# Routing each token through its two experts only, by tables in device memory, in a fused attention and mixture-of-experts layer

## The chip, the cores and the metric

The kernel runs on one core of a Trainium2 chip. The metric is the time of one execution on the device in microseconds (us), the median of several runs. The engines are PE (TensorE, matmuls), DVE (VectorE), ACT (ScalarE), POOL (GpSimd) and SP (SyncE). SP issues the plain DMAs, POOL the indirect ones, whose rows are chosen by a list of indices. Each engine runs its own instruction stream in order and waits on semaphores.

## The reference

The input x has 16 batches of 512 tokens with 128 features. Block-sparse attention comes first, then a feed-forward layer with 4 experts, each 128 to 512 to 128, of which every token uses the two with the highest router logits:

```python
x = x + _L0_attn_ref(_layernorm(x), qkv_w, proj_w, proj_b)
x = x + _L0_ffn_ref(_layernorm(x), w1, b1, w2, b2, wr, br)
# inside the second:
logits = xf @ wr + br
topk_vals, topk_idx = jax.lax.top_k(logits, K)          # K = 2 of E = 4
gates = jax.nn.softmax(topk_vals, axis=-1)
h = gelu(einsum('nd,edh->enh', xf, w1) + b1[:, None, :])
y = einsum('enh,ehd->end', h, w2) + b2[:, None, :]
c_sum = (gelu(b1) @ w2 + b2).sum(over experts)
out = einsum('nk,nkd->nd', gates, y_sel - c_sel + c_sum)
```

The attention splits the 512 keys into 8 blocks of 64. Each query block sees its own block and one selected block, by the means of q and k.

## The kernel before

Batches are software-pipelined. In iteration b of the main loop PE, DVE and ACT do the attention of batch b in eight steps, m = 0 to 7, one query block each; between these they prepare batch b + 1 (layer norm, q, k, v, selection of blocks) and finish the expert layer of batch b - 2. After the eight steps comes the **up phase**: 16 products of w1 with the normed tokens of batch b - 1.

One step m is a chain over three engines. PE turns the row maxima (`row_max`, L306), DVE reduces them to `nmax` (L592), PE adds the shift to the scores (`shift`, L313) and makes the scores of the next step (`scores`, L290), DVE takes the block maxima (`rmax`, L583), and the next `row_max` follows. ACT exponentiates (L820) and PE forms the weighted values (`weighted`, L324). The order on each engine is written out by hand.

The expert layer computes all 4 experts for all 512 tokens. `c_up` (L242 to L244) makes one 128x512 block of a hidden layer from three float32r matmuls of 512 columns, 16 per batch, and ACT applies Gelu (L854). `c_down` (L381) makes the output of one expert for 128 tokens by four float32 matmuls of 128 columns; the profile lists each of these as two instructions. There are 16 such groups of four per batch, two to a step m. DVE adds each result, times its gate, to the residual `x2` (L678), and adds the constant terms of the 4 experts (`mcols`, L667). `xn2hi` and `xn2lo` are the two parts of the normed tokens. The gate of an expert that was not chosen is zero.

The selection of blocks for batch b + 1 is a chain over DMAs. DVE computes `index` at m = 6 (L574), POOL gathers 128 rows of 6 KB (L920, `selected<-kv_table`), SP writes them back in another order (L995, `kv_chosen<-selected`) and reads them (L1002, `kv<-kv_chosen`), and the first `scores` of batch b + 1 waits for that; PE comes to it late in the up phase, after the 13th product. SP's queue also holds 32 copies per batch of q into a block-diagonal form (L990, `qdiag<-qpair`), the load of x and the store of the result.

Of the kernel before, what the change touches and what calls it, by code (L numbers as in the profile page):

```python
# [34 lines left out]
UP_SPREAD = 3 * C + 1  # L35

# [25 lines left out]
def layer(nc, x, wqkv_t, wproj_t, proj_b, w1, b1_t, w2, b2, wr, br, ident, head_sum,  # L62
          head_one, block_rank, row_mine, row_base, expert_before, expert_rows, own_block, head_mask,
          query_rows, key_rows, out):
    with ExitStack() as ctx:
# [6 lines left out]
        def sem(name):  # L72
            return ctx.enter_context(nc.semaphore(name))

        wqkv = sb("wqkv", [P, 3 * D])
# [24 lines left out]
        xs = [sb(f"xs{i}", [P, T, D]) for i in range(NX)]  # L100
# [11 lines left out]
        stage = [sb(f"stage{i}", [P, M, BS, 3], F32R) for i in range(2)]  # L112
# [30 lines left out]
        xn2hi, xn2lo = sb("xn2hi", [P, N], F32R), sb("xn2lo", [P, N], F32R)  # L143
# [7 lines left out]
        gate = [sb(f"gate{i}", [P, T, E]) for i in range(2)]  # L151
        mcols = sb("mcols", [P, E, D])
# [18 lines left out]
        chosen = [nc.dram_tensor(f"kv_chosen{b}", [H * M, HD * ROW], F32, kind="Internal").ap() for b in range(B)]  # L171

# [8 lines left out]
        x_in = [sem(f"x_in{i}") for i in range(NX)]  # L181
        table_out = [sem(f"table_out{i}") for i in range(2)]
# [16 lines left out]
        mean2_done, rstd2_done, xn2_done, split_hi, split_lo = (  # L199
            sem(n) for n in ("mean2_done", "rstd2_done", "xn2_done", "split_hi", "split_lo"))  # L200
# [17 lines left out]
        def times(b, ring):  # L218
# [4 lines left out]
        second = [(hsum, head_sum), (rank, block_rank), (mine_of, row_mine), (rbase, row_base), (hone32, head_one), (wproj, wproj_t)]  # L223
# [3 lines left out]
                 (hmask, head_mask), (qrows, query_rows), (krows, key_rows)]  # L227
# [9 lines left out]
        def down_list(b):  # L237
            return [(b, e, k) for e in range(E) for k in range(T)]

        def tensor(pe):  # L240
# [108 lines left out]
            def c_route(b, tiles):  # L349
                if tiles[0] == 0:  # L350
                    was = bank_a.next("route", b)
                    pe.wait_ge(bank_a.free, was)
                for k in tiles:
                    ins = pe.matmul(a_ps[:, k * E:(k + 1) * E], xn2T[:, k * P:(k + 1) * P], wrs[:], start=True, stop=True)
                if tiles[-1] == T - 1:
                    ins.then_inc(bank_a.full, 1)

            def c_up(b, k):
                e, c, i = k // C, k % C, up_bank(k)
                if k == 0:  # L360
                    pe.wait_ge(split_hi, b + 1)
                    pe.wait_ge(split_lo, b + 1)
                    if b == 0:
                        pe.wait_ge(w1_split, E)
# [7 lines left out]
                exact(up_ps[i], hi, lo, xn2hi[:], xn2lo[:]).then_inc(up_full, 1)  # L372

            def c_down(b, e, k, bank="y"):
                of, dst = banks[bank]
                was = of.next("down", b, e, k)
                pe.wait_ge(gelued, UPS * b + C * (e + 1))
                if was:
                    pe.wait_ge(of.free, was)
                for c in range(C):  # L380
                    ins = pe.matmul(dst[:, k * P:(k + 1) * P], hid[:, e * C + c, k * P:(k + 1) * P],  # L381
                                    w2s[:, e * C + c, :], start=(c == 0), stop=(c == C - 1))
# [971 lines left out]
```

## Time and profile before

| | |
|---|---|
| median of 3 runs | 1014.56 us (1013.66 to 1014.57) |
| the profiled execution: time | 1014.5 us |
| the profiled execution: span | 1012.5 us |
| PE busy | 927.7 us (92%) |
| DVE busy | 622.4 us (61%) |
| ACT busy | 461.4 us (46%) |
| POOL busy | 110.8 us (11%) |
| mean granted PE clock | 0.954 of full speed |

Busy time is the time in which an engine has an instruction under way. The profiled execution takes 2.0 us more than its span, which is counted from the first to the last event on the engines. The span has three parts: about 99 us until iteration 1 begins, the iterations 1 to 15, and a tail after the last iteration.

### The profile page before, as it was taken

The numbers are of one execution on the slowest core, as the hardware profiler recorded it, in microseconds if no ns is written. First come the engines' busy times: TensorE is split into PE (matmuls) and PEld (weight loads), VectorE is DVE, ScalarE is ACT, GpSimd is POOL, SyncE is SP. The second block draws the span as 40 slices with busy tenths as digits, with TensorE's granted clock in tenths as the row PEclk, the third lists the DMA queues.
The fourth block names the chain that finished last, engine by engine and source line by source line (L and its number), as shares of the span: only waits on it lengthen the run. The fifth ranks groups of instructions, "written<-read, shape, count | busy, mean of one in ns | idle before, by whom it ended". The sixth has DMA issues, their size and how long they took to land.

```text
span 1012.5 us, 27589 instructions
## 1 busy us (share of the span) xinstructions
PE 927.7 (92%) x11035; PEld 747.4 (74%) x11035; DVE 622.4 (61%) x1971; ACT 461.4 (46%) x740; POOL 110.8 (11%) x126
## 2 busy tenths in 40 slices
PE   3583889999999999999999999999999999999996
PEld 2362667777787777777787777778787878778896
DVE  6362656757576675747576675757576675755542
ACT  1131345273635436363644537363544637363541
POOL 3210101010010001010010101011010101000000
PEclk8685679999999999999999999999999999999999
DMA  7324051332505042241505133240604133150000
GB/s 213 108 69 120 3 154 34 108 93 61 140 7 172 24 134 67 74 126 31 170 6 149 48 118 82 72 128 8 182 15 148 51 86 114 51 140 2 12 1 24
DMA packets 87259, 84.63 MB, mean 84 GB/s; under 512 B 7492, under 2 KB 81864, under 8 KB 87112
## 3 DMA queue, kind: packets, MB, share of 16 engines
q1 hardware_dynamic: 84824, 70.24, 25.1%
q0 software_dynamic: 2304, 12.58, 3.4%
q8 instruction: 90, 1.47, 0.6%
q14 instruction: 41, 0.34, 0.1%
HBM read 32.47 MB, written 29.36 MB: 61 GB/s over the span
## 4 chain that ended last, share of the span: by engine, by line
PE 69%; DVE 16%; issue 5%; ACT 5%; SPq 3%; DMA 2%; POOL 0%; DVEq 0%; POOLq 0%
PE y_ps L381 21%; PE s_ps L290 8%; PE o_ps L324 6%; PE s_ps L313 5%; PE s_ps L242 5%; DVE rmax L583 5%; PE s_ps L244 4%; ACT hid L854 4%; PE s_ps L243 4%; DVE x L667 3%; SPq L990 3%; PE o_ps L331 2%; PE v_ps L299 2%; PE a_ps L251 2%; PE v_ps L306 2%
## 5 line engine op out<-in xcount | busy, mean ns | idle before, releaser
L381 PE MATMUL y_ps<-w2s,hid 128*128 128x128 f32 x1920 | 270.4, 284 | 0.7
L381 PEld LDWEIGHTS y_ps<-w2s,hid 128*128 128x128 f32 x1920 | 233.5, 192 | 31.0 <-issue 19.9
L820 ACT ACTIVATE prob<-s_ps 128x1024 f32<-128x1024 f32 x128 | 131.2, 1025 | 205.9 <-PE s_ps L313 205.6
L583 DVE TRANSPOSE_TENSOR_REDUCE rmax<-s_ps 128x16 bf16<-128x512 f32 x256 | 167.6, 693 | 93.1 <-PE s_ps L290 91.9
L854 ACT ACTIVATE hid<-s_ps,b1s 128x512 f32<-128x512 f32 x256 | 170.8, 688 | 32.1 <-PE s_ps L244 31.5
L290 PE MATMUL s_ps<-qdiag,kv 64*128 64x512 f32 x768 | 137.6, 465 | 20.5 <-DMA kv<-kv_chosen 20.5
L678 DVE SCALAR_TENSOR_TENSOR x<-y_ps,gate,x 128x128 f32<-128x128 f32 x240 | 81.5, 340 | 88.9 <-PE y_ps L381 87.1
L813 ACT COPY vaug<-v_ps 128x128 f32<-128x128 f32 x128 | 34.0, 266 | 207.7 <-PE v_ps L299 205.8
L290 PEld LDWEIGHTS s_ps<-qdiag,kv 64*128 64x128 f32 x768 | 86.1, 256 | 36.3 <-issue 28.7
L242 PE MATMUL s_ps<-xn2hi,w1hi 128*128 128x512 f32 x256 | 109.2, 426 | 1.7
L244 PE MATMUL s_ps<-xn2hi,w1lo 128*128 128x512 f32 x256 | 101.0, 395 | 0.0
L243 PE MATMUL s_ps<-xn2lo,w1hi 128*128 128x512 f32 x256 | 100.6, 393 | 0.0
L592 DVE TENSOR_REDUCE nmax<-v_ps 16x64 bf16<-16x256 bf16 x128 | 52.5, 410 | 70.2 <-PE v_ps L306 68.0
L324 PE MATMUL o_ps<-prob,vaug 128*32 128x64 f32 x4096 | 87.7, 228 | 5.0 <-DVE att L602 3.0
L313 PE MATMUL s_ps<-nmax,hone 16*128 16x64 bf16 x2048 | 84.5, 192 | 5.3 <-DVE nmax L592 5.0
L324 PEld LDWEIGHTS o_ps<-prob,vaug 128*32 128x32 f32 x4096 | 67.2, 113 | 28.0 <-issue 22.4
L313 PEld LDWEIGHTS s_ps<-nmax,hone 16*128 16x128 bf16 x2048 | 69.0, 95 | 22.0 <-DVE nmax L592 7.4
L667 DVE SCALAR_TENSOR_TENSOR x<-mcols,gate,x 128x128 f32<-128x128 f32 x256 | 69.7, 346 | 0.0
L242 PEld LDWEIGHTS s_ps<-xn2hi,w1hi 128*128 128x128 f32 x256 | 50.0, 195 | 17.0 <-ACT hid L854 8.8
L299 PE MATMUL v_ps<-idn,kv 128*128 128x128 f32 x128 | 42.1, 329 | 16.2 <-DVE x L611 10.6
L244 PEld LDWEIGHTS s_ps<-xn2hi,w1lo 128*128 128x128 f32 x256 | 48.3, 189 | 10.9
L828 ACT COPY oT<-o_ps 128x512 f32<-128x512 f32 x64 | 37.5, 585 | 40.4 <-PE o_ps L324 40.0
(128 smaller groups left out, 1012.3 us busy)
## 6 DMA issues: line engine op xcount, KB each, us to landing
kv_table<-stage SPq DMA_DIRECT2D x16, 768.0 KB, 3.9
kv<-stage SPq DMA_DIRECT2D x16, 768.0 KB
kv_chosen<-selected SPq DMA_DIRECT2D x16, 768.0 KB, 5.2
kv<-kv_chosen SPq DMA_DIRECT2D x16, 768.0 KB, 4.9
qdiag<-qpair SPq DMA_DIRECT2D x512, 16.0 KB
xs<-in_x SPq DMA_DIRECT2D x16, 256.0 KB, 2.8
out_x<-x SPq DMA_DIRECT2D x16, 256.0 KB, 2.3
hid<-in_w SPq DMA_DIRECT2D x1, 1024.0 KB
```

Of the source, the lines that this page charges most:

```text
L242: pe.matmul(dst, left_hi, right_hi, start=True, stop=False)
L243: pe.matmul(dst, left_hi, right_lo, start=False, stop=False)
L244: return pe.matmul(dst, left_lo, right_hi, start=False, stop=True)
L290: ins = pe.matmul(s_ps[i][:, half * N:(half + 1) * N].rearrange("p (h s) -> p h s", s=BS), keys, queries, start=n == 0, stop=False, skip_g ...
L313: ins = pe.matmul(s_ps[i][:, h * BS:(h + 1) * BS], hone[:, h, :], nmax[i][:], start=False, stop=True, skip_group_check=True)
L324: ins = pe.matmul(o_ps[32 * (h % HQ):32 * (h % HQ) + VW, h // HQ, i * BS:(i + 1) * BS], vaug[i][:, h, :], prob[i][:, h, :], start=True, st ...
L381: ins = pe.matmul(dst[:, k * P:(k + 1) * P], hid[:, e * C + c, k * P:(k + 1) * P], w2s[:, e * C + c, :], start=(c == 0), stop=(c == C - 1))
L583: v.tensor_reduce(rmax[m % 2][:, half * 8:(half + 1) * 8, :], s_ps[m % 2][:, half * N:(half + 1) * N].rearrange("p (a c) -> p a c", c=32), ...
L667: v.scalar_tensor_tensor(x2[i][:, k, :], mcols[:, e, :], gate[b % 2][:, k, e:e + 1], x2[i][:, k, :], ALU.mult, ALU.add).then_inc(added, 1)
L678: v.scalar_tensor_tensor(x2[i][:, k, :], src[:, k * P:(k + 1) * P], gate[b % 2][:, k, e:e + 1], x2[i][:, k, :], ALU.mult, ALU.add).then_in ...
L820: act.activation(prob[m % 2][:].rearrange("p h s -> p (h s)"), s_ps[m % 2][:], ACT.Exp, scale=SCALE).then_inc(exped, 1)
L854: act.activation(hid[:, k, :], up_ps[up_bank(k)], ACT.Gelu, bias=b1s[:, k:k + 1]).then_inc(gelued, 1)
```

## The change

Every token now goes only through its two experts. For each batch, each expert gets `CAP` = 352 slots, 1408 in all, and the expert matmuls run over an expert's 352 slots instead of 512 tokens. What is done, in the order of one batch:

- DVE ranks the logits (`c_picks`) and PE counts by four small matmuls how many earlier tokens chose each expert (`c_place`); DVE makes from the counts the slot number of both choices of each token (`slot`). Surplus tokens would go to spare rows, and a count over 352 would send the whole call to the general path at the end of the kernel.
- POOL scatters the 512 normed rows to `xn2_table` in device memory by 8 indirect DMAs of 128 rows of 512 bytes (`c_scatter`).
- SP loads the 1408 rows back (`load_slots`, 704 KB). PE turns them in three rounds of 4, 4 and 3 tiles (`c_slots`), and in each round ACT copies the high part and DVE forms the low part.
- `c_up` has 352 columns. `c_down` now has w2 as the stationary operand and 352 columns, four matmuls per expert, so its output has features on the partitions: ACT adds the constant term as a bias (`mT`), PE turns the result back in three rounds (`c_rows`), ACT copies it, and SP stores 704 KB to `y_table` (`store_slots`).
- POOL gathers each token's two result rows by 8 indirect DMAs (`c_take`), and DVE adds them with their gates (`c_combine`, 8 instructions). The 16 additions of L678 and the 16 of L667 are gone.

The results of a batch are combined one iteration later than before. To make room in memory, `xs` and `stage` have one buffer instead of two, and some constants lie inside `hid`. The core of the diff:

```diff
-                exact(up_ps[i], hi, lo, xn2hi[:], xn2lo[:]).then_inc(up_full, 1)
+                exact(up_ps[i][:, 0:CAP], hi, lo, xshi[:, of_expert(e)], xslo[:, of_expert(e)]).then_inc(up_full, 1)
+            def c_down(b, e, c):
+                if c == 0:
+                    was = bank_y.next("down", b, e)
+                    pe.wait_ge(gelued, UPS * b + C * (e + 1))
+                    pe.wait_ge(bank_y.free, was)
+                ins = pe.matmul(y_ps[:, 0:CAP], w2s[:, e * C + c, :], hid[:, e * C + c, :], start=c == 0, stop=c == C - 1)
+            def c_slots(b, r):
+                was = bank_a.next("slots", b, r)
+                if r == 0:
+                    pe.wait_ge(slots_in, 16 * (b + 1))
+                pe.wait_ge(bank_a.free, was)
+                for i, n in enumerate(tiles_of(r)):
+                    ins = pe.transpose(a_ps[:, i * P:(i + 1) * P], xslot[:, n, :], idn[:])
+            def c_scatter(b):
...
+                for k in range(TOP):
+                    for t in range(T):
+                        g.indirect_dma_start(
+                            out=xn2_table[b % 2][:, :],
+                            out_offset=bass.IndirectOffsetOnAxis(ap=slot[b % NG][:, k, t:t + 1], axis=0),
+                            in_=xn2[:, t, :], in_offset=None).then_inc(scattered, 16)
+            def c_take(b):
+                g.wait_ge(y_stored, 16 * (b + 1))
...
+                        g.indirect_dma_start(
+                            out=ytop[:, k, t, :], out_offset=None, in_=y_table[b % 2][:, :],
+                            in_offset=bass.IndirectOffsetOnAxis(ap=slot[b % NG][:, k, t:t + 1], axis=0)).then_inc(y_taken, 16)
+            def load_slots(b):        # SP
+                s.wait_ge(scattered, 16 * TOP * T * (b + 1))
...
+                s.dma_start(xslot[:], xn2_table[b % 2][0:SLOTS, :].rearrange("(n p) d -> p n d", p=P)).then_inc(slots_in, 16)
+            def store_slots(b):
+                s.wait_ge(bank_y.free, bank_y.at["rows", b, ROUNDS - 1])
...
+                s.dma_start(y_table[b % 2][0:SLOTS, :].rearrange("(n p) d -> p n d", p=P), yslot[:]).then_inc(y_stored, 16)
```

**POOL, one iteration of the steady part.** Before, from the layer norm of batch b + 1 to the gather of selected keys:

```order
L902 TENSOR_SCALAR veps<-mv 128x4
L904 TENSOR_TENSOR rstd<-veps,neg_half 128x4
L911 TENSOR_TENSOR xpb<-xs,projb 128x512
L926 TENSOR_TENSOR xn2lo<-xn2T,xn2hi 128x512
L920 DMA selected<-kv_table,index 128x1536
```

and with the change:

```order
L1034 TENSOR_SCALAR veps<-mv 128x4
L1036 TENSOR_TENSOR rstd<-veps,neg_half 128x4
L1075 DMA ytop<-y_table,slot 128x128 x8
L1043 TENSOR_TENSOR xpb<-xs,projb 128x512
L1064 DMA xn_table<-xn,slot 2048x128 x8
L1052 DMA selected<-kv_table,index 128x1536
```

Eight gathers (of batch b - 3) and eight scatters (of batch b - 1) now stand ahead of the gather of the selected keys.

**SP, one iteration.** With the change, from the store of the key table (at m = 4) to the load of the next x; the `qdiag` copies between these rows number 12 after the load of the slots, 5 before and 7 after the read of `kv_chosen`:

```order
L1128 DMA kv_table<-stage 128x8x192
L1132 DMA kv<-stage 128x8x192
L1169 DMA xslot<-xn_table 128x11x128
...
L1149 DMA kv_chosen<-selected 16x8x1536
...
L1156 DMA kv<-kv_chosen 128x8x192
...
L1179 DMA out_x<-x 128x4x128
L1175 DMA y_table<-yslot 128x11x128
L1118 DMA xs<-in_x 128x4x128
```

The load of the slots, which waits for the scatters, stands ahead of 12 of the q copies and of the write of `kv_chosen`; the store of the results stands at the end of the iteration.

**PE, the start of the up phase.** With the change:

```order
L378 MATMUL v_ps<-wproj,attT 128x128
L411 MATMUL a_ps<-idn,xslot 128x128 x4
L277 MATMUL s_ps<-xshi,w1hi 128x352
L278 MATMUL s_ps<-xslo,w1hi 128x352
L279 MATMUL s_ps<-xshi,w1lo 128x352
L411 MATMUL a_ps<-idn,xslot 128x128 x4
L277 MATMUL s_ps<-xshi,w1hi 128x352
L278 MATMUL s_ps<-xslo,w1hi 128x352
L279 MATMUL s_ps<-xshi,w1lo 128x352
L366 MATMUL o_ps<-idn,oT 128x128 x4
```

Before, the three matmuls of each product followed each other without the rounds of transposes (L411), which now stand before the first, after the first and after the third product.

## Rows read from the trace of the kernel before

**Rows 1.** The profile page: busy time, share of the span, instructions.
```profile
PE 927.7 (92%) x11035; PEld 747.4 (74%) x11035; DVE 622.4 (61%) x1971; ACT 461.4 (46%) x740; POOL 110.8 (11%) x126
```

**Rows 2.** Busy time by window, one batch: engines, granted clock, DMA share.
```profile
564.00:621.60 57.60, 56.08 (x688) 45.48 (x687) 37.99 (x122) 28.55 (x47) 6.16 (x7) 1.00 0.31 89
```

**Rows 3.** POOL's indirect gathers by time: start, duration, idle before.
```profile
21.62 2.31 POOL L920 DMA_INDIRECT selected<-kv_table,index  x1 [14.06 <-DMA kv_table<-stage]
...
486.74 1.10 POOL L920 DMA_INDIRECT selected<-kv_table,index  x1 [14.73 <-DVE index L574]
544.33 1.10 POOL L920 DMA_INDIRECT selected<-kv_table,index  x1 [14.73 <-DVE index L574]
```

**Rows 4.** Groups of PE instructions: count, busy us, mean ns, idle before.
```profile
L381 PE MATMUL y_ps<-w2s,hid 128*128 128x128 f32 x1920 | 270.4, 284 | 0.7
...
L331 PE MATMUL o_ps<-idn,oT 128*128 128x128 f32 x256 | 41.2, 285 | 0.0
```

**Rows 5.** PE in order of time, one up phase and its end.
```profile
492.80 0.48 PE L242 MATMUL s_ps<-xn2hi,w1hi 128*128 128x512 f32 x1
...
498.50 0.40 PE L242 MATMUL s_ps<-xn2hi,w1hi 128*128 128x512 f32 x1
...
499.19 0.40 PE L242 MATMUL s_ps<-xn2hi,w1hi 128*128 128x512 f32 x1
...
503.77 1.03 PE L290 MATMUL s_ps<-qdiag,kv 64*128 64x512 f32 x6
...
506.41 0.28 PE L306 MATMUL v_ps<-idn,rmax 128*16 128x128 bf16 x2
```

**Rows 6.** DVE in order of time: nmax of m = 0, 2, 6.
```profile
506.73 0.41 DVE L592 TENSOR_REDUCE nmax<-v_ps 16x64 bf16<-16x256 bf16 x1 [0.58 <-PE v_ps L306]
...
517.56 0.69 DVE L528 TENSOR_TENSOR xnlo<-a_ps,xnhi 128x512 fp32r<-128x512 f32 x1 [0.20 <-ACT xnhi L798]
518.17 0.40 DVE L592 TENSOR_REDUCE nmax<-v_ps 16x64 bf16<-16x256 bf16 x1
...
540.70 0.41 DVE L592 TENSOR_REDUCE nmax<-v_ps 16x64 bf16<-16x256 bf16 x1
```

**Rows 7.** SP's queue in order of time, one batch.
```profile
480.28 6.77 SPq L990 DMA_DIRECT2D qdiag<-qpair  x8
...
487.63 2.91 SPq L990 DMA_DIRECT2D qdiag<-qpair  x4
492.00 0.58 SPq L995 DMA_DIRECT2D kv_chosen<-selected  x1
492.62 5.24 SPq L990 DMA_DIRECT2D qdiag<-qpair  x5
497.97 0.38 SPq L1002 DMA_DIRECT2D kv<-kv_chosen  x1
```

**Rows 8.** DMA issues: size, median us from issue to landing.
```profile
kv<-kv_chosen SPq DMA_DIRECT2D x16, 768.0 KB, 4.9
...
idn<-in_ident SPq DMA_DIRECT2D x1, 64.0 KB, 2.4
```

**Rows 9.** DVE's four-part layer norm of x, at two places.
```profile
47.68 3.52 DVE L513 TENSOR_SCALAR xn<-xs,mv,rstd 128x128 f32<-128x128 f32 x4
...
513.51 1.11 DVE L513 TENSOR_SCALAR xn<-xs,mv,rstd 128x128 f32<-128x128 f32 x4
```

**Rows 10.** Busy time by window in iteration 1; the clock is third from the end.
```profile
128.00:132.00 4.00, 2.93 (x61) 2.08 (x59) 3.08 (x11) 1.13 (x2) 0.00 (x0) 1.00 0.09 16
...
136.00:140.00 4.00, 4.00 (x32) 2.93 (x28) 2.58 (x10) 1.61 (x2) 1.10 (x1) 0.50 0.69 165
```

**Rows 11.** The tail: PE's first and DVE's last work on the last batch.
```profile
963.32 0.60 PE L251 MATMUL a_ps<-idn,xn 128*128 128x128 f32 x4
...
1004.77 0.35 DVE L678 SCALAR_TENSOR_TENSOR x<-v_ps,gate,x 128x128 f32<-128x128 f32 x1 [0.54 <-PE v_ps L381]
```

More of the change, by code:

```diff
@@ L99, in layer @@
         NX, N2 = 2, 4
-        xs = [sb(f"xs{i}", [P, T, D]) for i in range(NX)]
+        xs = sb("xs", [P, T, D])
         xpb = [sb(f"xpb{i}", [P, T, D]) for i in range(NX)]
@@ L347, in c_columns, with c_route @@
                 columns(b, "xn2T", xn2)
[L349 to L353, printed above, removed]
-                    ins = pe.matmul(a_ps[:, k * E:(k + 1) * E], xn2T[:, k * P:(k + 1) * P], wrs[:], start=True, stop=True)
-                if tiles[-1] == T - 1:
-                    ins.then_inc(bank_a.full, 1)
+            def c_route(b):
+                was = bank_a.next("route", b)
+                pe.wait_ge(bank_a.free, was)
+                for k in range(T):
+                    ins = pe.matmul(a_ps[:, k * E:(k + 1) * E], xn2T[:, k * P:(k + 1) * P], wrs[:], start=True, stop=True)
+                ins.then_inc(bank_a.full, 1)
@@ new lines, in c_place @@
+            def c_place(b):
+                was = bank_a.next("place", b)
+                pe.wait_ge(picked, b + 1)
+                pe.wait_ge(bank_a.free, was)
+                if b == 0:
+                    pe.wait_ge(dve_set, LOWER)
+                pe.matmul(a_ps[:, 0:T * E], lower[:], picked_by[:].rearrange("p t e -> p (t e)"),
+                          start=True, stop=False, skip_group_check=True)
+                for k in range(T - 1):
+                    ins = pe.matmul(a_ps[:, (k + 1) * E:T * E].rearrange("p (t e) -> p t e", e=E), ones[:],
+                                    picked_by[:, k:k + 1, :].broadcast_to([P, T - 1 - k, E]),
+                                    start=False, stop=k == T - 2, skip_group_check=True)
+                ins.then_inc(bank_a.full, 1)
@@ L401, in expert_constants @@
                 ins.then_inc(bank_a.full, 1)
+                was = bank_a.next("bias_turned", 0)
+                pe.wait_ge(bank_a.free, was)
+                pe.matmul(a_ps[:, 0:E], mexp[:], idn[0:E, 0:E], start=True, stop=True).then_inc(bank_a.full, 1)
             def begin(b):
@@ L425, in tensor @@
                         weighted(b, m - 1)
-                    if down:
-                        c_down(*down.pop(0))
+                    if b >= 2:
+                        if half == 0 and e >= 2:
+                            c_rows(b - 2, e - 2)
+                        else:
+                            c_down(b - 2, e, 2 * half)
                     shift(b, m)
@@ L440, in tensor @@
                         o_rows(b, (m - 2) // 2)
-                    if down:
-                        c_down(*down.pop(0))
+                    if b >= 2:
+                        if half == 0 and e >= 2:
+                            c_down(b - 2, e, 0)
+                        c_down(b - 2, e, 2 * half + 1)
                     if m + 1 < M:
@@ new lines, in c_combine @@
+            def c_combine(b, k, tiles):
+                if k == 0 and tiles[0] == 0:
+                    v.wait_ge(y_taken, 16 * TOP * T * (b + 1))
+                    v.wait_ge(dve_step, gated[b])
+                for t in tiles:
+                    if k == 1:
+                        v.wait_ge(added, TOP * T * b + t + 1)
+                    v.scalar_tensor_tensor(x2[b % N2][:, t, :], ytop[:, k, t, :], gate[b % NG][:, k, t:t + 1], x2[b % N2][:, t, :],
+                                           ALU.mult, ALU.add).then_inc(added, 1)
@@ L881, in scalar @@
                             a_v(b + 1)
+                    if b >= 2 and m % 2:
+                        c_down(b - 2, m // 2)
                 o_copy(b, T - 1)
+                if b >= 1:
+                    c_slots(b - 1, 0)
                 for k in range(UPS):
@@ L1072, in layer @@
                 turns.add("gelu", e, c)
-        for e in range(E):
             turns.add("down", e)
```

510 lines of the change are left out of this document (309 added, 201 removed).

## The prediction

> **What bounds the kernel now.** First the page [rows 1]: PE is busy for 92% of the span, DVE for 61%, POOL for 11%. Then one batch of the steady part by windows [rows 2]: PE 56.1 of 57.6 us at full clock. POOL's gathers give the period: from 486.74 to 544.33, 57.6 us [rows 3]. Iterations 2 to 15 have this length, so PE's instruction stream bounds 14 x 57.6 = 806 of the 1012.5 us. The sum below is made on the profiled execution's 1014.5 us, which equals the median.
>
> **What leaves PE.** A group of `c_down` costs 270.4 / 240 = 1.13 us (1920 recorded instructions, eight to a group) [rows 4]; 16 of them are 18.0 us per batch. Per recorded instruction of 128 columns that is 141 ns. No row shows float32 with 352 columns. Bounds: if columns cost nothing, 141 ns; if all of it is columns, 388 ns. I take 320 ns, since one product of three 512-column matmuls takes 0.69 us (498.50 to 499.19) [rows 5], 0.45 ns per column for a one-instruction format, so about 0.9 for float32 and a small fixed part. New `c_down`: 16 x 2 x 0.32 = 10.3 us, a gain of 7.7. `c_up`: 0.69 x 352/512 = 0.475 with no fixed part, say 0.48, times 16: a gain of 3.3. New are 22 transposes at 41.2/256 = 0.16 us [rows 4], 3.5 us, and some 0.3 us of counting matmuls. Net on PE: 7.2 us per batch, to 50.4. That would be the period if PE could still be fed without waits.
>
> **What the steps allow.** It can't quite. The time from `nmax` of one step to the next is a chain PE - DVE - PE. From m = 0 to m = 2 it is 11.4 us, from m = 2 to m = 6 22.5 [rows 6]. In steps 0 and 1 the two groups of `c_down` lie beside DVE's work on the layer norm, the logits and `xnlo`; without them DVE becomes the late one, since the slot picks are added to it, and `xnlo` and `nmax` queue behind them. I count a gain of 0.7 + 0.6 us there, 0.3 in step 2 (gates and `c_place` are some twelve small DVE instructions), 1.2, 0.85, 1.3 and 0.95 in steps 3 to 6, where DVE no longer waits for a `c_down` between `nmax` and its next work, and none in step 7, which waits for the exponential. Sum 5.9 us of the 7.7.
>
> The up phase takes 13.6 us (492.80 to 506.41) [rows 5]. It gives 3.3, and pays 11 + 3 transposes (2.2 us) and the round trips of `c_slots`: PE turns, ACT copies, DVE subtracts in about 0.7 us (as in `xnlo`) [rows 6], then PE may go on. The first stands openly ahead of the first product, some 1.3 us. The second lies behind ACT's change of tables and the first Gelu, and PE reaches the third round before it is done: another 1.3. Together the up phase is 1.5 us longer than before. So by PE, DVE and ACT the period is 57.6 - 5.9 + 1.5 = 53.2 us.
>
> **The DMA circle.** The new work hangs on a circle that closes once per batch: take, scatter, load slots, then SP's queue, store, next take. Its length:
> - 8 gathers and 8 scatters on POOL at c each, with the 1.3 us of `xpb` between, and 2.4 us for the last scatter to land (the 64 KB load took 2.4 [rows 8]).
> - SP: 0.4 us to issue the load, then 8 + 4 copies of q, 7.3 + 2.9 us. Copies x4 took 2.91, the rest 6.77 to 7.75 for eight [rows 7].
> - From `kv_chosen` to the end of `kv<-kv_chosen`'s issue 6.3 us (492.00 to 498.35), then 7 copies at 0.73, 5.1 us, and two stores, 0.8.
> - 5.2 us until the 704 KB of results have landed; the 768 KB read took 4.9 [rows 8].
> Sum: 31.7 + 16c. With c = 1.10, the duration of the steady gathers of the same 128 rows [rows 3], plus 0.05 between two, it is 50.1 us, under 53.2, so it is hidden. It has 3 us to spare.
>
> The selection of keys is the other use of that queue. Its gather to `scores` takes 17 us now and PE arrives 0.9 us after the data [rows 3, 5, 7]. The scatters end about when SP has issued the key tables, so the load costs SP 1 us, and PE comes to `scores` 1.6 us later in the up phase than now. Hidden too, barely.
>
> For DVE and POOL getting in each other's way I add 0.5 us per batch (see the third rival). Period: 53.7.
>
> **Ends.** In iterations 0 and 1 nothing of `c_down` existed, so they only pay: slots, picks, longer constants, 3.5 us. The tail: now 49.2 us from the last turn of xn to the end of the span [rows 11], PE busy nearly throughout. After, it is a chain that nothing covers: route, picks and slots 8.4 us, 8 scatters 9.2, landing 2.4, load of slots 5, then four rounds of up and down (27) with the openly standing copies, store 5, 8 takes 9.2, landing 2.4, combine 2.2, and the 7.4 us that follow DVE's last addition now (1005.1 to 1012.5). That is 78 to 80 us: 31 more than before. Whatever the steady part gives, 34.5 us of it are lost at the ends.
>
> **Sum.** 1014.5 + 34.5 - 14 x (57.6 - 53.7) = 1014.5 + 34.5 - 54.6 = 994.4 us, 2% faster. The even point is a period of 55.1 us.
>
> **Rival 1, slower: POOL's indirect DMAs.** They decide once the circle passes 55.1, which is at c = 1.46 us. For more than 1.10: the first gather took 2.31 [rows 3], and there has never been a second one right behind a first. Against: 15 gathers at 1.10 with 6 KB rows, and the new rows are twelve times smaller. At c = 1.7 the period is 58.9 and the time 1067; at 2.31 it would be 68.7 and 1204. PE would then wait at `scores` for `kv<-kv_chosen` and DVE at `c_combine`.
>
> **Rival 2, slower: the clock.** PE had full clock in 128 to 132 us of iteration 1, with 2.93 of 4 us busy, and half of it at 136 to 140 [rows 10]; iteration 1 is the same loop without `c_down`. Steady batches are denser (some 50 of 53.7 us busy, by the sum), so I expect full clock, but the round trips of the up phase and the waits in steps 1 and 2 are gaps. If half of each batch ran at half clock, matmuls that now fill some 20 us would take up to 20 us more; DVE covers much of it. With 4 to 5 us per batch left the period is 58 and the time 1055.
>
> **Rival 3, even: DVE and POOL share a path.** The four parts of the layer norm of x took 3.52 us when POOL worked all through, 1.11 otherwise [rows 9], and the gather of 2.31 us began while DVE was in its start-up copies. In the new loop POOL is at indirect DMAs for 18 us per batch, from steps 0 to 5, where DVE's chain has just become the late one. The layer norm's 2.4 us and 0.1 to 0.2 us on each of the ten small instructions with two inputs make some 2 to 4 us on steps 0 to 4: period 55.2 to 57.2, time 1015 to 1043.
>
> The Trainium skill (SBUF — State Buffer, "Who interferes with whom") says that a DVE copy or tensor_scalar in a 2-port mode and a POOL instruction exclude each other for the whole instruction, and that DMAs issued by POOL starve meanwhile; an instruction of DVE with two SBUF inputs is held up as well by POOL's reads. By it each of the sixteen DMAs can hold DVE for its 1.1 us: with the four layer-norm parts alone that would be 4.4 us per batch, a period of 57.6 and 1049 us. The rows above agree that there is such a conflict; no row has an indirect DMA beside such a DVE instruction in the steady part.
>
> **Rival 4, faster:** float32 columns cost less than I take and the steps find other work: the period is the circle's 50.1 to 51, time 944 to 957.
>
> **Chances.** My forecast (period 52 to 55.5, time 970 to 1019) 0.47, of which 0.40 faster; rival 1 0.20, nearly all slower; rival 2 0.13; rival 3 0.12, a third of it within or under even; rival 4 0.08. Faster by over 0.2% (2 us, about what a measurement of this kernel tells from no change): 0.40 + 0.08 + 0.04 + 0.03 of rival 1 = 0.55. Within it 0.05, slower 0.40. The range reaches from rival 4's slower end to rival 1 at c = 1.7: 955 to 1065. The likeliest case's own range is 970 to 1019.
>
> **What the profile of the changed kernel would show.** Steps right: `c_down`'s instructions at 0.32 us of pace; the first round of `c_slots` with an idle PE of 1 to 1.5 us ahead of the first product; POOL's L1064 and L1075 at 1.1 us each, one behind the other; no wait of `scores` for a DMA; gathers of selected keys 53 to 54 us apart; a tail of about 80 us with PE idle at the scatters and at the takes. Wrong: gaps of several us at `scores` with `kv` as releaser (rival 1), a granted clock under 1.00 in steady windows (rival 2), L594 at well over 0.35 us each (rival 3).

## The result, and the profile of the changed kernel

The changed kernel is slower: 1036.4 us median of 4 runs (1033.5 to 1042.5) against 1014.4 us before, a ratio of 1.023 (95% interval 1.018 to 1.028). The profiled execution is the longest of the four, 1042.5 us with a span of 1039.5, so a few us of what follows are its own.

The page of the changed kernel (busy time and share of the span, then the chain that ended last, then groups: busy, mean ns | idle before, releaser):

```profile
PE 866.1 (83%) x9917; PEld 630.3 (61%) x9917; DVE 565.1 (54%) x1785; ACT 496.1 (48%) x901; POOL 338.1 (33%) x366
...
PE 52%; SPq 14%; DVE 11%; DMA 9%; issue 7%; ACT 4%; POOL 2%; POOLq 0%; ACTq 0%; DVEq 0%
...
L434 PE MATMUL y_ps<-hid,w2s 128*128 128x352 f32 x512 | 202.0, 493 | 13.7 <-ACT yT L946 8.2
L325 PE MATMUL s_ps<-qdiag,kv 64*128 64x512 f32 x768 | 139.6, 470 | 27.2 <-DMA kv<-kv_chosen 25.7
L1064 POOL DMA_INDIRECT xn_table<-xn,slot x128 | 124.0, 969 | 101.9 <-DVE slot L761 64.5
```

The row of `scores` in the page of the kernel before:

```profile
L290 PE MATMUL s_ps<-qdiag,kv 64*128 64x512 f32 x768 | 137.6, 465 | 20.5 <-DMA kv<-kv_chosen 20.5
```

PE lost 62 us of work against [rows 1] and the program got longer: PE now waits. `c_down` is busy for 202.0/512 = 0.395 us per recorded instruction. The 20.5 us for which `scores` waited for `kv<-kv_chosen` before are two waits, which end by 94 us. In the changed kernel two such waits are 15.3 of the 25.7 us; the other 10.4 us are nine waits in the steady part (L325), and these are new.

DVE in order of time, `nmax` of m = 0 in iterations 2 and 15:

```profile
165.70 0.41 DVE L673 TENSOR_REDUCE nmax<-v_ps 16x64 bf16<-16x256 bf16 x1 [0.37 <-PE v_ps L341]
...
903.20 0.41 DVE L673 TENSOR_REDUCE nmax<-v_ps 16x64 bf16<-16x256 bf16 x1 [0.37 <-PE v_ps L341]
```

Before, these two stand at 161.06 and 910.16. So the program divides in three. Up to iteration 2 it is 4.6 us late; the 13 periods take 737.5 us in place of 749.1, 56.7 each and not 57.6; and from 903.20 to the end of the span it takes 136.3 us in place of 102.3. 4.6 - 11.6 + 34.0 = 27.0 us, the difference of the spans. The ends cost what they cost; the steady part pays back too little.

The distances between successive `nmax`, as means over iterations 3 to 14, show where. "Up" is from m = 7 to the next m = 0. All kernels of this study are in the table, and the experiments below refer to it.

| kernel | m=0 | 1 | 2 | 3 | 4 | 5 | 6 | up | period |
|---|---|---|---|---|---|---|---|---|---|
| before | 5.42 | 6.02 | 5.06 | 5.45 | 6.76 | 5.27 | 6.14 | 17.51 | 57.62 |
| changed | 5.36 | 5.83 | 6.11 | 5.11 | 6.03 | 4.32 | 5.14 | 18.87 | 56.77 |
| e1 place early | 5.46 | 5.82 | 5.98 | 5.02 | 5.75 | 4.32 | 5.13 | 18.98 | 56.46 |
| e2 one row DMA | 5.36 | 5.85 | 6.06 | 4.78 | 5.75 | 4.32 | 5.14 | 18.99 | 56.24 |
| e3 before, less down | 4.66 | 5.35 | 4.77 | 4.79 | 6.30 | 4.82 | 5.69 | 17.79 | 54.18 |
| e4 last dense | 5.35 | 5.82 | 6.09 | 5.06 | 5.82 | 4.32 | 5.13 | 18.92 | 56.52 |
| e5 place split | 5.48 | 5.83 | 5.64 | 4.76 | 5.82 | 4.32 | 5.13 | 18.81 | 55.79 |
| e6 put early | 5.39 | 5.84 | 6.23 | 5.14 | 6.11 | 4.32 | 5.13 | 18.91 | 57.07 |
| e7 combined | 5.34 | 5.85 | 6.68 | 5.97 | 5.86 | 4.32 | 5.14 | 18.59 | 57.75 |
| e8 split, dense | 5.34 | 5.82 | 5.64 | 4.81 | 5.79 | 4.32 | 5.13 | 18.91 | 55.77 |
| e9 small load | 5.34 | 5.82 | 6.02 | 5.03 | 5.85 | 4.32 | 5.13 | 17.94 | 55.46 |
| e10 half down | 4.92 | 5.97 | 6.27 | 5.75 | 5.72 | 4.11 | 5.05 | 19.27 | 57.07 |
| e11 load later | 5.34 | 5.83 | 5.61 | 4.82 | 5.78 | 4.33 | 5.13 | 22.33 | 59.17 |

The changed kernel gains 2.2 us in steps 0 to 6 where 5.9 were forecast, and loses 1.4 in the up phase where 1.5 were. The missing gain is at the front: steps 0 to 3 were to give 2.8 us and lost 0.5, steps 4 to 6 gave 2.7 of 3.1. The loop of e4 is the same as the changed kernel's up to the last batch, and its period is 56.52 us, so two profiles of the same loop differ by 0.25 us per period.

Step 2 is 1.05 us longer than before. The timeline of PE and DVE there, from `nmax` of m = 2 to that of m = 3:

```profile
632.01 0.40 DVE L673 TENSOR_REDUCE nmax<-v_ps 16x64 bf16<-16x256 bf16 x1
...
634.24 1.31 DVE L664 TRANSPOSE_TENSOR_REDUCE rmax<-s_ps 128x16 bf16<-128x512 f32 x2 [0.87 <-PE s_ps L325]
...
635.36 0.21 PE L400 MATMUL a_ps<-picked_by,ones 128*128 128x12 bf16 x3
...
636.11 0.16 DVE L753 TENSOR_REDUCE full<-a_ps 128x1 f32<-128x16 f32 x1
...
636.32 0.50 PE L277 MATMUL a_ps<-xnhi,wqkvhi 128*128 128x512 f32 x1 [0.75 <-DVE full L753]
...
637.22 0.65 PE L359 MATMUL o_ps<-prob,vaug 128*32 128x64 f32 x32
...
638.07 0.41 DVE L673 TENSOR_REDUCE nmax<-v_ps 16x64 bf16<-16x256 bf16 x1 [1.03 <-PE v_ps L341]
```

The counts use PSUM bank a, and the projection of q comes next in that bank. DVE reads the counts only after `rmax` and `att`; PE stands for 0.75 us, and `weighted` (L359) and the transposes for `nmax` are queued behind. Step 1 has a wait of the same kind, which the kernel before has not: the transposes of the next batch's `xn` use bank a, and DVE reads the logits from it only after `rmax`. In the steady part:

```profile
517.63 0.63 PE L286 MATMUL a_ps<-idn,xn 128*128 128x128 f32 x4 [0.65 <-DVE logit L713]
```

The waits for `full` sum to 11.3 us over the program, those for `logit` to 9.6, in 14 places each.

What a series of `c_down` instructions costs, one behind the other, can be read from rows at full clock. The kernel before (x8) and e3 (x4), 128 columns:

```profile
506.62 1.16 PE L381 MATMUL y_ps<-w2s,hid 128*128 128x128 f32 x8
...
596.24 0.71 PE L382 MATMUL y_ps<-w2s,hid 128*128 128x128 f32 x4
```

and the changed kernel in a step (x2) and in the tail, 352 columns:

```profile
508.43 0.86 PE L434 MATMUL y_ps<-hid,w2s 128*128 128x352 f32 x2
...
925.77 1.42 PE L434 MATMUL y_ps<-hid,w2s 128*128 128x352 f32 x4
...
962.01 2.60 PE L434 MATMUL y_ps<-hid,w2s 128*128 128x352 f32 x8 [0.77 <-ACT yslot L955]
```

The four further instructions add (1.16 - 0.71)/4 = 0.11 us each and (2.60 - 1.42)/4 = 0.295 us each; about 0.25 us per series remain, whatever its length. So a column costs nearly the same in both, 0.88 and 0.84 ns, and there are fewer; the part per series stayed. PE is busy with `c_down` for 18.1 us of a batch before (218.67 to 276.29) and 12.9 us with the change (508.53 to 564.94): 5.2 us less.

The up phase by windows of 2 us (the granted clock is third from the end):

```profile
328.40:330.40 2.00, 2.00 (x14) 2.00 (x13) 0.55 (x5) 2.00 (x6) 1.24 (x2) 1.00 0.84 270
330.40:332.40 2.00, 1.07 (x6) 0.49 (x4) 1.12 (x4) 1.47 (x3) 0.03 (x1) 1.00 0.53 155
332.40:334.40 2.00, 0.90 (x4) 0.86 (x6) 0.00 (x0) 0.00 (x0) 0.00 (x0) 0.71 0.58 151
334.40:336.40 2.00, 2.00 (x9) 1.35 (x7) 1.24 (x2) 0.27 (x1) 0.00 (x0) 0.50 0.98 290
```

and PE there in order of time:

```profile
331.31 0.32 PE L279 MATMUL s_ps<-xshi,w1lo 128*128 128x352 f32 x1
333.50 1.65 PE L325 MATMUL s_ps<-qdiag,kv 64*128 64x512 f32 x6 [1.87 <-DMA kv<-kv_chosen]
```

PE waits 1.87 us for the selected keys, the granted clock falls to 0.50 (1.2 of 2.4 GHz), and `scores` takes 1.65 us in place of 1.03 [rows 5]. Of the 13 periods eight have a mean clock of 1.00 and last 56.4 us on average, five lie at 0.97 to 0.99 and last 57.3. So the clock adds some 0.35 us per period. This is a rough figure: the batches at full clock differ by more than a microsecond among themselves (55.73 to 56.99). The kernel before has 1.00 in the windows of its steady part [rows 2].

### The profile page after: what moved, and what is told of

Its sections match the earlier page's. It is cut to its first block, busy times and chain, and to the rows that moved or that the text cites. A ratio compares the mean times of both kernels' runs of the same rounds, so it can differ in the third digit from the quotient of the medians.

```text
span 1039.5 us, 25295 instructions
## 1 busy us (share of the span) xinstructions
PE 866.1 (83%) x9917; PEld 630.3 (61%) x9917; DVE 565.1 (54%) x1785; ACT 496.1 (48%) x901; POOL 338.1 (33%) x366
## 4 chain that ended last, share of the span: by engine, by line
PE 52%; SPq 14%; DVE 11%; DMA 9%; issue 7%; ACT 4%; POOL 2%; POOLq 0%; ACTq 0%; DVEq 0%
SPq L1144 11%; PE y_ps L434 11%; PE s_ps L325 11%; PE s_ps L348 6%; DMA kv<-kv_chosen 6%; DVE rmax L664 5%; PE o_ps L359 5%; PE s_ps L277 2%; PE v_ps L341 2%; PE o_ps L366 2%; PE a_ps L277 1%; PE v_ps L378 1%; PE s_ps L279 1%; PE s_ps L278 1%; PE a_ps L411 1%
## 5 line engine op out<-in xcount | busy, mean ns | idle before, releaser
L434 PE MATMUL y_ps<-hid,w2s 128*128 128x352 f32 x512 | 202.0, 493 | 13.7 <-ACT yT L946 8.2
L325 PE MATMUL s_ps<-qdiag,kv 64*128 64x512 f32 x768 | 139.6, 470 | 27.2 <-DMA kv<-kv_chosen 25.7
L1064 POOL DMA_INDIRECT xn_table<-xn,slot x128 | 124.0, 969 | 101.9 <-DVE slot L761 64.5
L935 ACT ACTIVATE hid<-s_ps,b1s 128x352 f32<-128x352 f32 x256 | 134.9, 559 | 30.5 <-PE s_ps L279 28.8
L1075 POOL DMA_INDIRECT ytop<-y_table,slot x128 | 123.6, 965 | 71.3 <-issue 33.7
L277 PE MATMUL s_ps<-xshi,w1hi 128*128 128x352 f32 x256 | 98.8, 386 | 27.9 <-DVE xslo L709 25.1
L434 PEld LDWEIGHTS y_ps<-hid,w2s 128*128 128x128 f32 x512 | 81.7, 190 | 55.7 <-issue 35.6
L325 PEld LDWEIGHTS s_ps<-qdiag,kv 64*128 64x128 f32 x768 | 87.2, 258 | 42.3 <-issue 33.9
L359 PE MATMUL o_ps<-prob,vaug 128*32 128x64 f32 x4096 | 88.6, 229 | 5.9 <-ACT prob L904 5.2
L359 PEld LDWEIGHTS o_ps<-prob,vaug 128*32 128x32 f32 x4096 | 67.5, 113 | 37.4 <-issue 22.7
L278 PE MATMUL s_ps<-xslo,w1hi 128*128 128x352 f32 x256 | 85.4, 334 | 0.0
L279 PE MATMUL s_ps<-xshi,w1lo 128*128 128x352 f32 x256 | 85.4, 334 | 0.0
L709 DVE TENSOR_TENSOR xslo<-a_ps,xshi 128x512 fp32r<-128x512 f32 (+1 forms) x48 | 31.1, 647 | 84.6 <-ACT xshi L942 84.6
L277 PEld LDWEIGHTS s_ps<-xshi,w1hi 128*128 128x128 f32 x256 | 52.1, 204 | 38.0 <-DVE xslo L709 29.9
```

Of the source, the lines that this page charges most:

```text
L277: pe.matmul(dst, left_hi, right_hi, start=True, stop=False)
L278: pe.matmul(dst, left_hi, right_lo, start=False, stop=False)
L325: ins = pe.matmul(s_ps[i][:, half * N:(half + 1) * N].rearrange("p (h s) -> p h s", s=BS), keys, queries, start=n == 0, stop=False, skip_g ...
L359: ins = pe.matmul(o_ps[32 * (h % HQ):32 * (h % HQ) + VW, h // HQ, i * BS:(i + 1) * BS], vaug[i][:, h, :], prob[i][:, h, :], start=True, st ...
L434: ins = pe.matmul(y_ps[:, 0:CAP], w2s[:, e * C + c, :], hid[:, e * C + c, :], start=c == 0, stop=c == C - 1)
L935: act.activation(hid[:, k, :], up_ps[up_bank(k)][:, 0:CAP], ACT.Gelu, bias=b1s[:, k:k + 1]).then_inc(gelued, 1)
```

## The experiments

**What PE's relief is worth.** Two kernels leave out part of `c_down` and change nothing else.

e3, the kernel before:

```diff
+                last = 2 if k < 3 else 3
-                for c in range(C):
+                for c in range(last):
```

> The kernel before, with 28 of the 64 matmuls of c_down left out in each batch (products over two or three of the four parts of the hidden layer), so PE is relieved of 28 x 0.281 = 7.9 us per batch in steps 0 to 7 and nothing of the routing is added. By the recorded prediction (the steps let 5.9 of 7.7 us through): period 57.6 - 6.0, plus some 12 us in the tail where PE is busy throughout, time about 915 to 925. Theory C (even without the routing the steps are bound by the chain PE - DVE - PE, and only about 2 to 3 us of the relief come through): 960 to 975.

Measured: 957.8 us, ratio 0.941 (0.936 to 0.945), 2 us below the fast end of theory C and over 30 above the recorded prediction. The table shows 40.12 - 36.38 = 3.7 us of gain in steps 0 to 6. The 7.9 us of the expectation share out the cost per series as well; by the trace PE's busy time with `c_down` falls from 18.1 to 11.8 us per batch, so 3.7 of 6.3 us came through, 59%. I had counted 5.9 of 7.7, 77%. Steps 0 to 2 gave 1.7 us, what the forecast has for them (1.6); steps 3 to 6 gave 2.0 of 4.3. Two batches by window:

```profile
217.58:271.02 53.44, 50.23 (x632) 39.32 (x632) 37.88 (x122) 28.59 (x47) 6.16 (x7) 1.00 0.33 95
...
324.90:379.60 54.70, 51.68 (x632) 40.66 (x633) 37.88 (x123) 28.84 (x47) 6.16 (x7) 0.97 0.33 93
```

Where PE is relieved from 56.1 to 50.2 us, five of the 13 batches get a mean clock of 0.97 and last 54.7 us, against 53.9 for the mean of the eight at full clock, with nothing of the routing in the kernel. One of those eight lasts 54.90, with a wait of 1.38 us for the selected keys.

e10, the changed kernel:

```diff
+                if c in (1, 2):
+                    return
                 ins = pe.matmul(y_ps[:, 0:CAP], w2s[:, e * C + c, :], hid[:, e * C + c, :], start=c == 0, stop=c == C - 1)
```

> Leaves out two of the four parts of c_down's product in every batch (16 recorded instructions at 0.395 us, 6.3 us of PE per batch), one product in each step; all else as in the changed kernel. If the steps give back what PE is relieved of at the rate that I had recorded (0.75): period down by 4.7, with 4 us in the tail about 967. Theory C (the steps are bound by the chain PE - DVE - PE, and give back under 0.4): period down by 1 to 2.5, time 997 to 1018.

Measured: 1042.6 us, ratio 1.030 (1.026 to 1.034), slower than both theories allow. It is 6 us above the changed kernel's median, but the two intervals just overlap, so that it is slower than that kernel is likely and not certain. Three batches by window:

```profile
166.89:221.57 54.68, 46.33 (x602) 34.45 (x602) 32.18 (x102) 30.64 (x57) 12.62 (x14) 1.00 0.42 118
729.57:786.69 57.12, 47.79 (x602) 35.38 (x603) 34.17 (x111) 30.60 (x57) 20.46 (x22) 0.97 0.51 141
786.69:847.64 60.95, 53.48 (x602) 38.91 (x603) 36.22 (x111) 30.88 (x57) 20.28 (x22) 0.86 0.42 117
```

At full clock the steps 0 to 6 of the batch at 221.57 sum to 36.4 us, the shortest of the changed kernel to 37.2: 0.8 us of gain for the 5.5 that PE does less in these seven steps. So PE's amount of work is hardly what sets a step any more. Ten of the 13 batches have a mean clock below 1.00 (five in the changed kernel), and the slower ones give up the gain. The batch at 0.86 is 60.95 us long though PE has 6.3 us less to do, but not by the clock alone. In its step 2 an instruction of DVE that takes 0.2 us elsewhere ends with POOL's `xpb`, which runs beside it from 799.8 to 801.1:

```profile
799.14 1.97 DVE L747 TENSOR_TENSOR gate<-gtop,gsum 128x8 f32<-128x8 f32 x1
```

Two of the 13 batches, at 671.34 and 786.69, have such a hold. The others below full clock have none.

**Step 2.** e1 makes the counts earlier:

```diff
+                    if b >= 1 and m == 2:
+                        c_place(b - 1)
                     shift(b, m)
...
-                        gated[b - 1] = c_gates(b - 1)
+                        c_place(b - 1)
```

> Nothing is left out; c_place is moved ahead of the shift of step 2 on PE and ahead of c_gates on DVE, so that bank a is free before PE reaches the projection of q. Theory A (the wait of the projection of q for DVE's read of the counts is what step 2 loses, 11.3 us over the program as bank a's wait): step 2 goes from 6.1 back to about 5.1 us and the time falls by 10 to 14 us, to 1022 to 1026. Rival (DVE itself is late in steps 1 and 2 and the order only moves the wait): step 2 stays near 6 or step 3 takes it over, the time stays within 4 us of 1036.

Measured: 1034.5 us, ratio 1.021 (1.017 to 1.025); step 2 stays at 5.98. The timeline of that place:

```profile
686.27 1.60 DVE L761 TENSOR_SCALAR slot<-slotf 128x8 uint32<-128x8 f32 x1
686.56 1.28 POOL L1043 TENSOR_TENSOR xpb<-xs,projb 128x512 f32<-128x512 f32 x1
...
687.79 1.30 DVE L664 TRANSPOSE_TENSOR_REDUCE rmax<-s_ps 128x16 bf16<-128x512 f32 x2
```

`slot`, which takes 0.17 us elsewhere, now begins just ahead of POOL's `xpb`, ends with it, and holds back `rmax` by 1.4 us. The time is what the rival had forecast, and its reason too: the new order only moves the wait, from PE to DVE. What bank a costs was still to be measured. e5 leaves only the three reads of the bank at the early place:

```diff
-                        gated[b - 1] = c_gates(b - 1)
+                        where = c_place(b - 1)
...
-                        c_place(b - 1)
+                        c_slot_of(b - 1, where)
+                        gated[b - 1] = c_gates(b - 1)
```

> Nothing is left out. As in the first try the counts are made ahead of the shift of step 2, but DVE does only the three reads of bank a there and leaves the other four instructions of c_place (slot among them, which took 1.60 us beside POOL's xpb and held back rmax) for after o_rows. Theory A (the wait of the projection of q is what step 2 loses): step 2 goes from 6.04 to 5.0 to 5.2 us, the period falls by 0.8 to 1.0, time 1022 to 1026. Rival (another wait of the same size stands behind it, such as the turn of yT or weighted for o_ps): step 2 stays above 5.7, time within 4 us of 1035.

Measured: 1026.9 us, ratio 1.014 (1.011 to 1.017), 9.5 us less than the changed kernel. The period falls by 1.0 as expected, 0.47 of it in step 2 (6.11 to 5.64), 0.35 in step 3 (5.11 to 4.76) and 0.21 in step 4; against e4's loop it falls by 0.7, and 9.5 us over 13 periods are 0.7 too. So the counts in bank a cost 0.7 to 1.0 us per period. Theory A stands for the size; it has not brought step 2 back to 5.06, and 5.64 is just under the 5.7 of the rival.

**POOL and the DMA queue.** e2 leaves one scatter and one take:

```diff
-                for k in range(TOP):
-                    for t in range(T):
+                for k in range(1):
+                    for t in range(1):
                         g.indirect_dma_start(
```

> Leaves out 7 of the 8 scatters and 7 of the 8 takes of each batch (the rows of the other tokens are not moved); all else is as in the changed kernel. By the recorded prediction (the DMA circle is hidden) only the tail gets shorter, by 14 x 1.26 = 17.6 us, and the period stays at 56.8: about 1018. Theory B (the scatters hold back SP's load and with it the copies of q and the put of the selected keys, so that scores waits for kv): the waits of scores for kv (25.7 us over the program) vanish as well, the period falls by 1.5 to 2.5 us, time 983 to 997.

Measured: 1020.7 us, ratio 1.006 (1.004 to 1.009), 15.7 less than the changed kernel. The stretch from `nmax` of iteration 15 to the end falls from 136.3 to 123.7 us; the period falls by 0.5 (by 0.3 against e4) and the waits of `scores` for `kv` are still 27.7 us. POOL's sixteen DMAs are hidden in the steady part, as forecast; theory B falls.

e9 leaves the scatters and reads almost nothing back:

```diff
-                s.dma_start(xslot[:], xn2_table[b % 2][0:SLOTS, :]
+                s.dma_start(xslot[:, 0:1, :], xn2_table[b % 2][0:P, :]
```

> Leaves out ten of the eleven tiles of the load of slots (64 KB are read in place of 704, the rest of the experts' input is zero); all else as in the changed kernel. Theory F (the load of slots shares the 16 DMA engines with the key tables and with the gather, all of them busy at 0.99 from 482 to 490, and slows the copies of q and the gather's landing): kv<-stage issues in 1.7 us in place of 2.3, the put comes 5.3 us behind the gather in place of 7.3, the waits of scores for kv go from 25.7 to under 8 us and the up phase from 18.9 to 17.7 to 18.2; with the 5 us that the tail saves, 1015 to 1024. Rival G (the wait of scores is one of SP's queue, by the number of its entries): only the tail's 5 us are saved, 1029 to 1032.

Measured: 1020.6 us, ratio 1.005 (1.003 to 1.007). SP's queue of the changed kernel:

```profile
481.47 2.24 SPq L1132 DMA_DIRECT2D kv<-stage  x1
483.81 0.66 SPq L1169 DMA_DIRECT2D xslot<-xn_table  x1
484.51 10.31 SPq L1144 DMA_DIRECT2D qdiag<-qpair  x12
494.87 0.58 SPq L1149 DMA_DIRECT2D kv_chosen<-selected  x1
```

and of e9:

```profile
523.21 0.67 SPq L1134 DMA_DIRECT2D kv<-stage  x1
525.70 0.46 SPq L1172 DMA_DIRECT2D xslot<-xn_table  x1
526.20 9.77 SPq L1146 DMA_DIRECT2D qdiag<-qpair  x12
536.02 0.58 SPq L1151 DMA_DIRECT2D kv_chosen<-selected  x1
```

The gathers stood at 487.61 and 529.35, so the put came 7.26 us behind it, and 6.67 in e9. Over the last 14 gathers the distance is 7.1 us on average in the changed kernel, 6.3 in e9 and 5.5 before. (The 2.24 and 0.67 us of `kv<-stage` are not the load's doing: values from 0.67 to over 2.2 us stand in the traces of all three kernels.) In e9 the waits of `scores` for `kv` fall from 25.7 to 15.0 us, of which 14.8 are the two of the start; the steady part keeps 0.24 of its 10.4 us, and the up phase falls from 18.87 to 17.94. Rival G falls: without the bytes, the same entries in the queue do far less harm. The put moved by 0.9 us and not by the 2 of theory F, so the size of F was wrong; that the load's traffic makes the keys late is shown.

e6 puts the keys earlier, past four copies of q:

```diff
-                    place_q(b + 1, 1, range(4))
                     put_selected(b + 1)
-                    place_q(b + 1, 1, range(4, 9))
+                    place_q(b + 1, 1, range(6))
                     take_selected(b + 1)
-                    place_q(b + 1, 1, range(9, H))
+                    place_q(b + 1, 1, range(6, H))
```

> Nothing is left out; SP puts the selected keys four copies of q earlier and takes them three copies earlier. Theory D (in the up phase scores waits for kv, since SP's queue is late with the put: 1.6 us by the longer issue of kv<-stage and 0.66 by the load of slots): the put moves from 7.3 to about 4 us behind the gather, the waits of scores for kv (25.7 us) vanish, the up phase goes from 18.9 to 17.8 to 18.2 us and the batches at 0.97 of the clock get fewer: period down by 0.8 to 1.2, time 1019 to 1025. Rival (the up phase is set by the round trips of c_slots and the products, and PE would wait there anyway): up phase above 18.5, time 1031 to 1036.

Measured: 1046.6 us, ratio 1.031 (1.029 to 1.032), a miss on both sides: the up phase is unchanged and steps 2 to 4 got longer by 0.2 us together. e7 adds e5's order and e4's tail to it:

> Nothing is left out; the split counts, the earlier put and the dense last batch together. If the three add up (1.0 and 1.0 us per period over 13 to 14 periods, 32 us in the tail): 976 to 985, which is 3 to 4% under the kernel before. If the two edits of the steady part turn out as their rivals say: 1000 to 1005.

Measured: 1020.8 us, ratio 1.005 (1.003 to 1.008), slower than either sum. SP, POOL and DVE in order of time in e7:

```profile
593.07 6.87 SPq L1200 DMA_DIRECT2D qdiag<-qpair  x8
603.24 0.58 SPq L1205 DMA_DIRECT2D kv_chosen<-selected  x1
609.97 0.38 SPq L1212 DMA_DIRECT2D kv<-kv_chosen  x1
617.69 0.44 SPq L1235 DMA_DIRECT2D out_x<-x  x1
618.23 0.45 SPq L1231 DMA_DIRECT2D y_table<-yslot  x1
```

```profile
596.24 0.97 POOL L1109 DMA_INDIRECT selected<-kv_table,index  x1 [9.76 <-DVE index L671]
...
622.90 1.10 POOL L1132 DMA_INDIRECT ytop<-y_table,slot  x1 [1.83 <-DMA y_table<-yslot]
...
632.89 1.29 POOL L1100 TENSOR_TENSOR xpb<-xs,projb 128x512 f32<-128x512 f32 x1
```

```profile
633.15 1.08 DVE L774 TENSOR_TENSOR place<-place,spare 128x16 f32<-128x16 f32 x1
```

SP had been free since 599.94, and the put still came 7.0 us behind the gather: it now waits for the gather's data, which lands beside the load of slots and the key tables. And the copies of q that were moved behind the take hold back the store of the results. The takes begin 4.9 us after `nmax` of m = 0 (618.02) in place of 3.4, `xpb` with them, and steps 2 and 3 grow by 1.0 and 1.2 us over e5. The trace shows how. The later `xpb` falls on DVE's small instructions for the slots, and one of them, `place` here, lasts 1.08 us in place of 0.17. Of the 12 iterations 3 to 14 nine have such a hold, of 0.7 to 2.0 us, and their step 2 is 6.3 to 7.5 us long; the three without one stay at 5.6. This is the conflict of the third rival, met by POOL's `tensor_tensor` and not by its DMAs. The DMA circle is not what binds: an estimate of its length in e7, the 52.0 us worked out below and 2.2 for the three copies, is under the period of 57.8.

e11 lets the load go behind eight copies of q, on top of e8 (e4's and e5's edits together, shown last):

```diff
-                if b >= 1:
-                    load_slots(b - 1)
                 if b + 1 < B:
                     place_q(b + 1, 0, range(8, H))
+                if b >= 1:
+                    load_slots(b - 1)
```

> Nothing is left out; the split counts, the dense last batch, and the load of slots moved eight copies of q later in SP's queue. Theory F (contention of the load with the gather): the gather lands sooner and the put moves up by the load's 0.66 us of issue, but the load lands 6 us later and PE waits for the slots at the head of the up phase: 2 to 4 us per batch more, time 1020 to 1045. Rival G (queue alone, the slots have slack): 0.7 us less per period, 984 to 990.

Measured: 1042.2 us, ratio 1.027 (1.025 to 1.029). PE waits 37.0 us in 14 places for the slots, up to 3.2 each, and the up phase is 22.33 us. So the load can't go eight copies later, and since it waits for the scatters, not earlier either. A smaller shift was not tried.

**The tail.** e4 sends only the last batch through all four experts as before (`c_up` and `c_down` over 512 tokens, no scatter, load, store or take for it):

```diff
-            c_scatter(B - 1)
-            for n in (B - 3, B - 2, B - 1):
+            for n in (B - 3, B - 2):
                 c_take(n)
```

> Nothing is left out; the last batch alone goes through all four experts as in the kernel before, so its scatters, load of slots, store and takes are gone from the tail. Theory: the tail from the last turn of xn falls from 85.9 us to between 50 and 56 (49.2 before, plus what remains of batch 14's rows), time 1036 - 32 = 1002 to 1007. Rival (the takes of batch 14, which wait for its rows, end last): tail 65 to 70, time 1015 to 1020.

Measured: 1004.5 us, ratio 0.990 (0.987 to 0.993), 32 us less than the changed kernel. The last `nmax` of m = 0 and the span:

```profile
897.81 0.41 DVE L689 TENSOR_REDUCE nmax<-v_ps 16x64 bf16<-16x256 bf16 x1 [0.37 <-PE v_ps L346]
```

```profile
core 0: 1001.0 us, clock 0.947
```

103.2 us from there to the end, 102.3 before and 136.3 in the changed kernel. In that one it is this chain:

```profile
980.37 1.11 PE L411 MATMUL a_ps<-idn,xslot 128*128 128x128 f32 x4 [9.89 <-DMA xslot<-xn_table]
...
1018.67 0.94 POOL L1075 DMA_INDIRECT ytop<-y_table,slot  x1 [12.02 <-DMA y_table<-yslot]
```

e8 puts e4 and e5 together:

> Nothing is left out; the split counts and the dense last batch, without the earlier put. If their gains add up (9.5 us and 32 us, as each measured by itself): 993 to 997, 2% under the kernel before. If they overlap: 998 to 1003.

Measured: 996.8 us (6 runs), ratio 0.983 (0.980 to 0.987). The gains add up: 1.7% faster than the kernel before.

## Why the prediction was wrong

Forecast 994.4 us; the changed kernel took 1036.4, and 1042.5 in the profiled execution on which the terms below are measured. It lies within the range, on the other side of no change.

- **"What the steps allow" is the step that failed.** 5.9 us per period were counted and 2.2 came (2.5 in e4). These 3.7 us are more than the whole miss of the period (56.7 for 53.7), since the up phase and rival 3 cost 0.6 less than forecast. Four things in it have a number:
  1. The relief that goes into the sum: 7.7 us were taken off `c_down`, and PE's busy time with it fell by 5.2 (18.1 to 12.9). The price of a column was right: 0.295 us per instruction of 352 columns within a series, against the 0.32 taken. What was left out is the 0.25 us that each series costs beside its instructions. The 141 ns of the forecast are an average over series of eight, and the new series are of two and four. So it is paid 14 times per batch in place of 16, and an instruction comes to 0.395 us, just over the upper bound of 388 ns, which scaled that average by columns.
  2. The counts in bank a: 0.7 to 1.0 us per period, shown by e5.
  3. The logits in bank a: PE waits 0.65 us per period for DVE's reading. No run takes this wait away, so what it costs the period is open. For 2 and 3 I had costed the order of DVE's new work, but not who is next in the bank that it reads.
  4. The rate: e3 shows that even in the old loop 59% of PE's relief comes through in the steps, not 77%, and e10 that a further relief brings little.

  As an estimate, 59% of 5.2 us is 3.1, less the 1.0 of point 2 is 2.1, against 2.2 measured. But that doesn't hold step by step: e3 gained 2.4 us in steps 0 to 3, where the changed kernel lost 0.5. How the 3.7 us divide among the four is not shown.
- **Up phase:** +1.5 forecast, +1.36 measured, but made of other parts. The first round of `c_slots` stands openly as forecast, and the products have their 0.475 us. The second round is hidden, and in its place stands what "hidden too, barely" had dismissed: `scores` waits for the selected keys. e9 shows 0.9 us per period for the traffic of the load; the prediction had counted 1 us of SP's time for it and nothing for its bytes.
- **The DMA circle:** an indirect DMA takes 0.97 us and follows the last after 0.30, so c = 1.27 and the circle 52.0 us, hidden (e2). Rival 1 is out. Timing inside it matters all the same: with three copies of q in the wrong place e7 has a period 2 us longer than e5 and e8, by the way of rival 3.
- **Rival 2, the clock,** was right in kind and small in the changed kernel: some 0.35 us per period. More batches fall below full clock as PE is relieved (none before, five of 13 in e3; five in the changed kernel, ten in e10).
- **Rival 3, DVE and POOL:** in the changed kernel one period of the 13 has a hold of this kind, a step 2 of 6.85 us, so the 0.5 us per period did not appear; most periods of e1, e6 and e7 have one. The layer norm beside POOL's takes lasted:

```profile
626.59 1.29 DVE L594 TENSOR_SCALAR xn<-xs,mv,rstd 128x128 f32<-128x128 f32 x4
```

1.29 us beside a take of 0.94 us, 1.11 in [rows 9]. By the rule of the Trainium skill (SBUF — State Buffer, "Who interferes with whom"), that a DVE `tensor_scalar` in a 2-port mode and a POOL instruction exclude each other for the whole length, each of the four parts could be held for a DMA's 0.94 us; the trace, which doesn't name the mode, does not agree for POOL's indirect DMAs. For POOL's `tensor_tensor` it agrees: the `slot` of e1 was held to the end of the 1.28 us of `xpb`, from 0.17 to 1.60 us.
- **Ends:** start 4.6 for 3.5, tail 34.0 for 31; e4 shows that the routing of the last batch is nearly all of the tail's loss. And the sum took 14 periods of gain where 13 lie between the two ends: one gain of 3.9 us counted too often.

Check of the sum, from 994.4: 13 x (56.73 - 53.7) = 39.4, the fourteenth gain 3.9, the ends 1.1 + 3.0, gives 1041.8 against 1042.5.

Open is what else holds step 2 at 5.64 us in e5 (5.06 before), what the wait for the logits costs, and why the granted clock falls in some batches of the same length and not in others.

## What to carry to other kernels

In a software pipeline that bounces between engines, a busy share of 92% doesn't mean that work taken from that engine comes off the period: take some away on its own first (here 59% came through, then 0.8 of 5.5 us). Price a group of matmuls from rows of two lengths, since an average hides what each group costs by itself. With each new producer ask who is next in the buffer or PSUM bank that it uses, and with each new transfer which late transfer shares the DMA engines with it. A detour through memory pays in batches that something covers; give the last one the direct path.

## What the runs showed of the hardware that was not expected

- Less work on PE, lower clock: e10 leaves out work of PE, and the mean granted clock of its four runs is 0.879 to 0.894, against 0.921 to 0.934 in the changed kernel. Its median time is no shorter (1042.6 and 1036.4 us). In two of its 13 batches a hold of DVE by POOL stands beside the low clock, in the others below full clock none.
- float32 matmuls at full clock: within an unbroken series a recorded instruction with 352 columns took 0.295 us and one with 128 columns 0.11, 0.84 and 0.88 ns per column, and each series about 0.25 us more, for two, four or eight instructions alike.
- Eight indirect DMAs of 64 KB follow each other at 1.26 us, as 0.95 us and a fixed 0.30.
- Beside POOL's `tensor_tensor` of 1.28 us, DVE's `slot`, `place` and `gate`, of 8 or 16 elements per partition, took up to 2.0 us in place of 0.2 where they met it (e1, e7, e10); beside its indirect DMAs of 0.94 us, four parts of the layer norm together took 1.29 us in place of 1.11.
